# Layernorm scaling moved to ScalarE, the first four expert products in four banks, their low parts on GpSimd

**Profiler page.** One profiled execution on the slowest core, in us unless ns is written; L12 is line 12 of the kernel. 1 busy time (PEld: TensorE's weight loads), 2 busy tenths in 40 slices (PEclk: granted clock), 3 DMA queues, 4 the chain that ended last, 5 costly groups with the idle time before them and its releaser, 6 DMA issues.

```text
span 802.8 us, 27816 instructions
## 1 busy us (share of the span) xinstructions
PE 773.0 (96%) x11373; PEld 507.9 (63%) x11373; DVE 601.2 (75%) x1556; ACT 469.3 (58%) x811; POOL 620.5 (77%) x632
## 2 busy tenths in 40 slices
PE   6899999999999999999999999999999999879996
PEld 2255666566656665666566656665666678757774
DVE  4878787878787878787868786878687723787887
ACT  4346666665666566666665666666666683235552
POOL 6678898889889898899799879988999994123443
PEclk9699999999999999999999999999999999999999
DMA  4620404040404040404040404130412400000000
GB/s 145 132 64 2 94 2 104 2 94 2 104 2 93 3 103 3 93 6 100 2 94 18 88 2 94 29 77 2 94 41 67 122 3 2 2 2 2 15 14 27
DMA packets 18796, 39.00 MB, mean 49 GB/s; under 512 B 2720, under 2 KB 10304, under 8 KB 18560
## 3 DMA queue, kind: packets, MB, share of 16 engines
q1 hardware_dynamic: 16624, 35.68, 20.0%
q10 hardware_dynamic: 2064, 1.70, 0.7%
HBM read 5.53 MB, written 1.05 MB: 8 GB/s over the span
## 4 chain that ended last, share of the span: by engine, by line
PE 73%; issue 11%; POOL 8%; DVE 2%; DMA 1%; POOLq 0%; ACT 0%; DVEq 0%; ACTq 0%
PE bank L591 14%; PE bank L588 14%; PE bank L607 10%; PE bank L542 10%; PE bank L608 8%; PE bank L618 8%; POOL prob_lo L1329 4%; POOL prob_lo L1309 4%; PE bank L490 2%; PE bank L491 2%; PE bank L492 2%; PE bank L590 2%; PE bank L553 2%; DVE part_max L1005 1%; DMA ops<-max_rows 1%
## 5 line engine op out<-in xcount | busy, mean ns | idle before, releaser
L1309 POOL TENSOR_TENSOR prob_lo<-prob 128x512 f16<-128x512 f32 (+1 forms) x576 | 556.5, 993 | 73.4 <-ACT prob L838 70.8
L838 ACT ACTIVATE prob<-bank 128x512 f32<-128x512 f32 (+1 forms) x576 | 329.0, 573 | 229.6 <-PE bank L591 218.0
L1005 DVE TENSOR_REDUCE part_max<-bank 128x1 f32<-128x512 f32 x384 | 238.2, 683 | 51.2 <-PE bank L542 49.5
L588 PE MATMUL bank<-ops 128*128 128x512 f16 (+3 forms) x640 | 222.1, 347 | 0.2 <-DMA ops<-max_rows 0.2
L591 PE MATMUL bank<-ops 96*128 96x512 f16 (+3 forms) x640 | 220.7, 350 | 0.0
L607 PEld LDWEIGHTS bank<-v_ext,prob 128*128 128x128 bf16 x2176 | 167.4, 99 | 80.1 <-issue 34.0
L607 PE MATMUL bank<-v_ext,prob 128*128 128x65 f16 x2176 | 212.6, 193 | 0.7 <-ACT prob L838 0.7
L608 PE MATMUL bank<-v_ext,prob 128*128 128x64 f16 x2176 | 211.4, 194 | 0.0
L608 PEld LDWEIGHTS bank<-v_ext,prob 128*128 128x128 bf16 x2176 | 156.4, 97 | 34.6
L618 PE MATMUL bank<-v_ext,prob_lo 128*128 128x65 f16 x2176 | 159.6, 193 | 0.9 <-POOL prob_lo L1309 0.8
L1002 DVE CUSTOM_DVE_ANT_0 bank<-bank,wide_max 128x128 f32<-128x128 f32 (+3 forms) x256 | 118.0, 523 | 14.9 <-PE bank L542 13.2
(11 more groups left out here) (165 smaller groups left out, 1170.1 us busy)
## 6 DMA issues: line engine op xcount, KB each, us to landing
ops<-pair_qk SPq DMA_DIRECT2D x62, 256.0 KB, 4.4
ops<-pair_qk SPq DMA_DIRECT2D x15, 512.0 KB, 4.6
w2T<-pair_qk SPq DMA_DIRECT2D x8, 256.0 KB, 5.6
w1T<-pair_qk SPq DMA_DIRECT2D x7, 256.0 KB, 5.9
w_cur<-w_all ACTq DMA_DIRECT2D x7, 192.0 KB, 4.7
x_sb<-in_L_attn_x_dram SPq DMA_DIRECT2D x4, 256.0 KB, 4.6
oT<-in_L_attn_w_kv_up_dram SPq DMA_DIRECT2D x1, 1024.0 KB, 8.3
ops<-pair_qk SPq DMA_DIRECT2D x8, 128.0 KB, 2.9
```

Source lines behind the costliest of these rows:

```text
L588: nc.tensor.matmul(part, ops[h][:, KA, keys], ops[h][:, QA, qs], start=True, stop=False)
L838: nc.scalar.activation(prob[:, n % RING, 0:width], score_bank[n % 2][:, 0:width], ACT.Exp).then_inc(exps, 1)
L1005: ins = nc.vector.tensor_reduce(part_max[:, t, g:g + 1], src[:, 0:n], AX.X, ALU.max)
L1309: nc.gpsimd.tensor_tensor(prob_lo[:, n % RING, 0:width], src, hi_of(src), ALU.subtract).then_inc(lo_pool, 1)
```

**Timings so far.**

| what | value |
|---|---|
| median of three runs | 806.23 us |
| the profiled execution's own time | 804.53 us |
| its span in the trace | 802.8 us |
| TensorE matmul busy, share of the span | 773.0 us, 96% |
| VectorE busy | 601.2 us, 75% |
| ScalarE busy | 469.3 us, 58% |
| GpSimd busy | 620.5 us, 77% |
| mean of one relu of ScalarE, 128x512 (L905), from 726 us on | 688 ns |
| mean of one square root of ScalarE, 128x4 (L926), from 726 us on | 205 ns |
| mean of one scaled tile of VectorE, 128x128 (L1091), from 726 us on | 546 ns |
| mean of one low part of GpSimd, 128x512 (L1329), from 726 us on | 1164 ns |
| the last layernorm's four scaled tiles on VectorE (L1236), from 799.36 us on | 1.11 us |

**Task.**

```python
x = layernorm(x + attention(x))                       # (x - mean) / sqrt(var + eps), no scale or shift
logits = x @ Wg.T + bg
w, idx = top_k(logits, 2);  w = softmax(w)
h = relu(einsum('td,ehd->eth', x, W1) + b1)           # all 8 experts for all tokens
y = einsum('eth,eoh->eto', h, W2) + b2
comb = (one_hot(idx, 8) * w[..., None]).sum(axis=1)
out = layernorm(x + einsum('eto,te->to', y, comb))
```

**Change tried.** ScalarE multiplies and shifts the tiles in both layernorms, as (x times 1/std) + shift, with shift = -mean times 1/std made by VectorE; in the last chunk of the output it takes the second two tiles and VectorE the first two. In the first chunk of the experts, `down(0)` and `down(1)` write into banks 6 and 7, so that four products need no `add`; `up(2)`, the gate and `down` are reordered, and the transposes of the combination weights and the biases come two experts later. GpSimd makes the low parts of both blocks of the first four experts. ScalarE's `relu(2)` now stands ahead of the Exp.

```diff
+TURN_COMB = 4
+FIRST_LOW = 4
...
         def y_bank(e, c, j):
+            if c == 0 and e < 2:
+                return bank[6 + e]
             return bank[6] if (c, e) == (NCH - 1, EXPERTS - 1) and j >= TPC // 2 else bank[4 + e % 2]
...
             def down(e, c):
-                wait(pe, y_added, y8 + (e - 1))
-                pe.wait_ge(hid_lo_dve, y8 + (e + 1))
-                pe.wait_ge(hid_lo_pool, y8 + (e + 1))
+                if c > 0 or e >= 4:
+                    wait(pe, y_added, y8 + (e - 1))
+                pe.wait_ge(hid_lo_even, y8 + (e + 1))
+                pe.wait_ge(hid_lo_odd, y8 + (e + 1))
...
             up(0, 0)
             up(1, 0)
+            up(2, 0)
             turn_x1(3)
             gate(2)
+            pe.wait_ge(res_done, NCH)
+            down(0, 0)
             gate(3)
+            down(1, 0)
             pe.wait_ge(x1t_lo, NCH)
-            down(0, 0)
-            up(2, 0)
-            down(1, 0)
...
-                    if c == 0 and e == AHEAD:
+                    if c == 0 and e == TURN_COMB:
                         pe.wait_ge(comb16_ready, 1)
-                    if c == 0 and e < AHEAD + NCH:
-                        for n in (e - AHEAD) // 2 * 2, (e - AHEAD) // 2 * 2 + 1:
+                    if c == 0 and TURN_COMB <= e < TURN_COMB + NCH:
+                        for n in (e - TURN_COMB) // 2 * 2, (e - TURN_COMB) // 2 * 2 + 1:
                             bias(n) if e % 2 else turn_comb(n)
...
+            def scale_tiles(n, src, tiles, done):
+                act.wait_ge(scale_ready, n)
+                for t in tiles:
+                    ins = nc.scalar.activation(src[:, t, :], src[:, t, :], ACT.Identity, bias=shift[:, t:t + 1], scale=rstd[:, t:t + 1])
+                ins.then_inc(done, 1)
+            def scale_x1(c):
+                scale_tiles(c + 1, x1, range(c * TPC, (c + 1) * TPC), x1_ready)
             root(0)
+            scale_x1(0)
             root(1)
+            scale_x1(1)
             x1_hi(0)
             root(2)
+            scale_x1(2)
             x1_hi(1)
             x1_hi(2)
             relu(0, 0)
             root(3)
+            scale_x1(3)
             relu(1, 0)
             x1_hi(3)
+            relu(2, 0)
             act.wait_ge(gap_ready, 1)
             nc.scalar.activation(top[:, 3, :], top[:, 2, :], ACT.Exp).then_inc(gap_exp, 1)
-            relu(2, 0)
...
                     if c > 0 and e == AHEAD + 2:
                         out_root(c - 1)
+                    if c > 0 and e == AHEAD + 3:
+                        scale_tiles(NCH + c, y_acc, range((c - 1) * TPC, c * TPC), out_ready)
                 if last:
                     out_root(c)
+                    scale_tiles(2 * NCH, y_acc, range(NT - TPC // 2, NT), out_ready)
...
-            def normalised(c, src, done):
-                slot = c * TPC
-                link(nc.vector.reciprocal(rstd[:, slot:slot + TPC], std[:, slot:slot + TPC]))
-                for j in range(TPC):
-                    ins = nc.vector.tensor_scalar(tile(src, c, j), tile(src, c, j), mean_var[:, slot + j, 0:1],
-                                                  rstd[:, slot + j:slot + j + 1], ALU.subtract, ALU.mult)
-                ins.then_inc(done, 1)
+            def scaling(c):
+                ts = slice(c * TPC, (c + 1) * TPC)
+                link(nc.vector.reciprocal(rstd[:, ts], std[:, ts]))
+                nc.vector.scalar_tensor_tensor(out=shift[:, ts], in0=mean_var[:, ts, 0], scalar=-1.0, in1=rstd[:, ts],
+                                               op0=ALU.mult, op1=ALU.mult).then_inc(scale_ready, 1)
...
-            rest(0, 0)
             x1_lo(3)
-            rest(1, 0)
...
-            rest(2, 0)
...
             def chunk(c, last):
...
-                        rest(e + 1, c)
+                        if c > 0 or e + 1 >= FIRST_LOW:
+                            rest(e + 1, c)
...
                     if c > 0 and e == AHEAD + 2:
-                        out_normalised(c - 1)
+                        dve.wait_ge(std_ready, NCH + c)
+                        scaling(c - 1)
...
+            for i in range(BLOCKS):
+                if i % HALVES or i < FIRST_LOW * HALVES:
+                    hidden_rest(i, 0, hid_lo_odd if i % HALVES else hid_lo_even)
+            with pool.Fori(1, NCH) as c:
                 h16 = pool.snap(c * BLOCKS)
                 for e in range(EXPERTS):
+                    hidden_rest(e * HALVES + 1, h16, hid_lo_odd)
```

More of the change, by code:

```diff
@@ L320, in carve @@
                                                    **dict(zip(letters[1:], shape[1:])))
-        stats, mean_var, std, rstd = carve(NT, 6), carve(NT, 2), carve(NT), carve(NT)
+        stats, mean_var, std, rstd, shift = carve(NT, 6), carve(NT, 2), carve(NT), carve(NT), carve(NT)
         logit, comb, comb_ws, rank = carve(NT, EXPERTS), carve(NT, EXPERTS), carve(NT, EXPERTS), carve(EXPERTS)
@@ L372, in block_kernel @@
         x1_ready = sem("x1_ready")
+        scale_ready = sem("scale_ready")
         x1t_done, x1t_hi, x1t_lo = sem("x1t_done"), sem("x1t_hi"), sem("x1t_lo")
@@ L379, in block_kernel @@
         hid_done, hid_act = sem("hid_done"), sem("hid_act")
-        hid_lo_dve, hid_lo_pool = sem("hid_lo_dve"), sem("hid_lo_pool")
+        hid_lo_even, hid_lo_odd = sem("hid_lo_even"), sem("hid_lo_odd")
         y_done, y_half = sem("y_done"), sem("y_half")
@@ L383, in block_kernel @@
         out_ready, out_written = sem("out_ready"), sem("out_written")
+        first_half_ready = sem("first_half_ready")
         def wait(eng, s, value):
@@ L478, in _ @@
             pair(PAIRS - 1, LAST_STEPS, True)
-            for n, (first, end) in enumerate([(c * TPC, (c + 1) * TPC) for c in range(NCH - 1)] + [(NT - TPC, NT - TPC // 2), (NT - TPC // 2, NT)]):
-                sp.wait_ge(out_ready, n + 1)
-                sp.dma_start(out[0, first * P:end * P, :].rearrange("(t p) c -> p t c", p=P), y_acc[:, first:end, :]).then_inc(out_written, DMA)
+            for c in range(NCH - 1):
+                sp.wait_ge(out_ready, c + 1)
+                sp.dma_start(out[0, c * CH:(c + 1) * CH, :].rearrange("(t p) c -> p t c", p=P),
+                             y_acc[:, c * TPC:(c + 1) * TPC, :]).then_inc(out_written, DMA)
+            for ready, value, first in ((first_half_ready, 1, NT - TPC), (out_ready, NCH, NT - TPC // 2)):
+                sp.wait_ge(ready, value)
+                sp.dma_start(out[0, first * P:(first + TPC // 2) * P, :].rearrange("(t p) c -> p t c", p=P),
+                             y_acc[:, first:first + TPC // 2, :]).then_inc(out_written, DMA)
             sp.wait_ge(out_written, (NCH + 1) * DMA)
@@ L930, in chunk @@
                     relu(e, c)
-                    if c == 0 and e in (AHEAD + 1, AHEAD + NCH - 1):
-                        read_comb(e - AHEAD - 1)
+                    if c == 0 and e in (TURN_COMB + 1, TURN_COMB + 3):
+                        read_comb(e - TURN_COMB - 1)
                     if c > 0 and e == AHEAD + 2:
                         out_root(c - 1)
+                    if c > 0 and e == AHEAD + 3:
+                        scale_tiles(NCH + c, y_acc, range((c - 1) * TPC, c * TPC), out_ready)
                 if last:
                     out_root(c)
+                    scale_tiles(2 * NCH, y_acc, range(NT - TPC // 2, NT), out_ready)
             for c in range(NCH):
@@ L1102, in first_norm @@
                 dve.wait_ge(std_ready, c + 1)
-                normalised(c, x1, x1_ready)
+                scaling(c)
             def x1_lo(c):
@@ L1114, in rest @@
                 src = prob[:, i % HID_RING, :]
-                nc.vector.tensor_tensor(prob_lo[:, i % HID_RING, :], src, hi_of(src), ALU.subtract).then_inc(hid_lo_dve, 1)
+                nc.vector.tensor_tensor(prob_lo[:, i % HID_RING, :], src, hi_of(src), ALU.subtract).then_inc(hid_lo_even, 1)
             dve.wait_ge(b2_hi, 1)
@@ L1181, in start_sum @@
                 if c == 0:
-                    dve.wait_ge(y_added, AHEAD + 2)
+                    dve.wait_ge(y_added, TURN_COMB + 2)
                 nc.vector.scalar_tensor_tensor(out=y_acc[:, ts, :], in0=bank[6 + c % 2][:, :].rearrange("p (t d) -> p t d", d=C), scalar=1.0 / WS,
@@ L1211, in out_variances @@
                 variances(c, y_acc, var_ready)
-            def out_normalised(c):
-                dve.wait_ge(std_ready, NCH + c + 1)
-                normalised(c, y_acc, out_ready)
             def finish():
@@ L1233, in finish @@
                 dve.wait_ge(std_ready, 2 * NCH)
-                link(nc.vector.reciprocal(rstd[:, slot:slot + TPC], std[:, slot:slot + TPC]))
-                for j in range(TPC):
+                scaling(c)
+                for j in range(TPC // 2):
                     ins = nc.vector.tensor_scalar(tile(y_acc, c, j), tile(y_acc, c, j), mean_var[:, slot + j, 0:1],
                                                   rstd[:, slot + j:slot + j + 1], ALU.subtract, ALU.mult)
-                    if j % 2:
```

(22 more changed lines are left out.)

**Predicted.** Others hold TensorE in the first stretch; from then on TensorE binds, busy 20.00 of 20 us. 806.2 + 0 (first stretch) + 2.6 (middle) + 0.3 (last chunk) - 0.2 (end) = 808.9 us, range 804.8 to 811.0.

**After the run.** The edit cost 0.78% of the run time.

The changed kernel takes 811.79 us (median of six, 808.98 to 817.7), the kernel before 806.14 us (six runs); the ratio, taken over all these runs and not from the two medians, is 1.0078, with an interval of 1.0042 to 1.0115. The forecast, 808.9 us, had the side right and about half of the size; its range ended at 811.0, so the measured time lies 0.8 us outside it. The profiled execution took 812.82 us, its span is 810.8 us.

What follows compares the result with a forecast made beforehand.

Steps and rivals of the forecast that it cites:

- the middle: Output layernorms amid the experts, two chunks: ScalarE's scaling delays relu(6), TensorE has no slack to recover; +2.6 us.
- the first stretch: Attention's end to the experts' start, about 690 to 720 us: gains and new waits cancel; -1.1 to +1.0, likeliest 0.
- ScalarE's four tiles: Middle, ahead of relu(6): ScalarE scales four tiles in an estimated 1.2 us, between its 128x4 and 128x512 times.
- Down(6): Middle: down(6) waits for the later relu(6) and GpSimd's low part, and slips by about 1.3 us.
- The last chunk and the end: Last chunk: down(7) waited for GpSimd anyway, so about +0.3 us; the end, split over two engines, gives back 0.2.
- the split over two engines: Kernel's end: output scaling split over two engines gives 0.2 us back.
- the overlap of GpSimd's low parts with VectorE's choice of experts: First stretch: GpSimd's low parts now run while VectorE chooses experts; no separate size given.
- the logits 1.5 us later: First stretch: the logits come behind down(0), about 1.5 us later than before.
- The way to the other side: Four early products hide the choice, some 4 of 5.9 us go; middle costs only 2: 804.2 us; faster 0.19.

**Why the prediction was right in its side and wrong in its size.**

The main cause of the outcome is the place of ScalarE's scaling in its queue. In each of the last three chunks of tokens, the scaling of the previous chunk's output stands ahead of relu(6), ScalarE's eviction of the hidden blocks of expert 6, and waits for VectorE's sum, reciprocal and shift. So relu(6) begins 1.96 us behind the reciprocal (last chunk) instead of 0.39 us ahead of it: 0.79 us of this is waiting, 1.56 us the scaling itself. TensorE had nothing to spare: chunks come 22.93 us apart instead of 21.3. Three runs show it. With the output scaling of these chunks put back on VectorE the kernel took 806.29 us, a ratio of 1.0019 to before, where the whole change has 1.0078. With the same instructions one relu later it took 806.76 us, 1.0020. And with this scaling alone put into the kernel before it took 811.25 us, 1.0057, with the chunks 22.94 us apart.

The forecast was 2.7 us over before, the medians lie 5.7 us apart. In the profile the middle and the last chunk cost 4.1 us instead of 2.7; what is left, by subtraction some 1.6 us, falls to the first stretch, the part between attention and the first output layernorm, which the forecast put at nothing. These two terms are the steps that failed. Point by point:

- **The middle, forecast at 2.6 us for two chunks.** The mechanism was right and its size was off: 3.23 us. The mis-sized term is ScalarE's four tiles, put at 1.2 us by interpolation between a 128x4 and a 128x512 instruction; they took 1.65 us, 0.41 each. Down(6), TensorE's second product of expert 6, slipped by 1.62 us instead of 1.3. The Trainium skill, page "ScalarE: Activation LUTs", section "Rules for kernel authors", budgets about 0.3 us per instruction with a per-partition bias and 0.83 ns per element; an estimate by that page is 0.41 us for 128 elements, and the trace agrees.
- **The last chunk and the end, forecast at 0.3 and -0.2 us.** From the third reciprocal to the last square root it took 9.97 us instead of 9.17, so 0.8 us: down(7), the next second product, waited for GpSimd's low part 0.18 us instead of 1.08 and so gave back 0.9 of the 1.62 us. From that root to the end of the span the split over two engines gave nothing back: 3.94 us after, 3.89 before.
- **The first stretch, forecast at 0 (-1.1 to +1.0 us).** The forecast named the overlap of GpSimd's low parts with VectorE's choice of experts, but gave it no price. The choice took 10.11 us instead of 7.33, and the first stretch 3.4 us more in the profiled execution. With GpSimd's low parts of experts 2 to 5 cut to 32 of 512 columns the choice took 6.59 us and the stretch 5.8 us less, in part because GpSimd's own time was cut with them. The choice began 1.1 us later than before, where the forecast had the logits 1.5 us later. The Trainium skill, page "SBUF — State Buffer", section "Who interferes with whom", says that a VectorE instruction with both inputs in SBUF contends with a GpSimd instruction that reads SBUF; the trace agrees: 128x128 tensor_tensor instructions of the choice took 0.69 to 1.17 us beside a low part and 0.29 otherwise, and the first sums, with one input in PSUM, took 2.35 us for eight before, with a low part beside them for 0.98 us, and 2.36 after, where one met only their last 0.26 us. One input did not always spare an instruction: the cast behind the sums took 0.94 us beside a low part, and 0.21 before.
- **The clock, absent from the forecast.** TensorE's granted clock stayed at 1.00 through the waits of the first stretch before. In the profiled execution of the change it fell to 0.50 behind a wait of 4.0 us, while there was work again, and that took some 1.7 us. In the profiles of the two kernels in which only the output scaling was put back on VectorE or moved one relu later, it fell earlier in the same first stretch, behind a wait of 2.2 us for a relu; two products ran slowly then, but TensorE would have had to wait for VectorE behind them anyway, and the clock was back at 0.97 to 1.00 when that ended. There the stretch cost 1.0 and 0.3 us over before. So in single executions the first stretch cost 0.3 to 3.4 us; two profiles of the stretch as it was before differ by 0.8 us themselves (63.96 and 63.13 us).
- **The way to the other side, some 4 us from the first four products in four free banks.** Part of it shows only with work left out: with those low parts cut to 32 columns the first stretch is 2.4 us shorter than before, and with the scaling one relu later besides, the kernel took 803.26 us, 0.9979 of before. As made, with whole low parts, the change has not shown that gain: with the scaling one relu later alone it took 806.76 us.

What stays open is how the rest of the timed loss, 0.3 to 2.7 us with the middle put back, divides into contention, GpSimd's own time and clock: that was read in single profiles only.

**What to carry to other kernels.**

When work is moved to an engine with time to spare, ask what it stands ahead of in that engine's queue and when its last input comes: here ScalarE cost TensorE 1.6 us a chunk by waiting and scaling in front of a relu, and nothing one relu later. Moving elementwise work to GpSimd is not free beside a chain of VectorE instructions with two inputs in SBUF; price the overlap before counting the gain. Compare traces by stretches with their own start, since parts that were not changed may differ by microseconds (here 2.7 us at the end of attention).

**What the runs showed of the hardware.**

- ScalarE's scaling of a 128x128 tile with per-partition scale and shift took 0.41 us a tile (1.65 us for four); VectorE's two-scalar form took 0.28 us a tile (1.11 us for four) where no GpSimd instruction met it, and 0.48 (1.93 us for four) where one did.
- A 128x128 tensor_tensor of VectorE took up to 1.17 us beside GpSimd low parts of 1.04 us each, and 0.29 us without one; a 128x128 cast took 0.94 us beside one, and 0.21 us without.
- With the same instructions in attention, its end moved by up to 2.7 us between the executions profiled here.
